# A graph network on one core: key rows spread by TensorE, a ring of eight, clearing by half blocks

**Profiler page.** How to read it: one execution, slowest core, us unless ns; L and a number is a source line. 1 busy time by engine, 2 the same in 40 slices (tenths; PEclk the granted TensorE clock), 3 DMA queues, 4 the chain that set the end, 5 groups by cost and what they waited for, 6 DMA issues and landing times.

```text
span 4357.7 us, 88025 instructions
## 1 busy us (share of the span) xinstructions
PE 3135.5 (72%) x26717; PEld 2897.3 (66%) x26717; DVE 2516.4 (58%) x11482; ACT 2144.4 (49%) x3978; POOL 2351.1 (54%) x2044
## 2 busy tenths in 40 slices
PE   4555555333333466666997739967999999999999
PEld 3344333222222356565996739867999999999999
DVE  6766666444444799997222223487666555555444
ACT  1222222111111355555996739855555666666665
POOL 3677777777777888888888888422111000000111
PEclk8555555555555799998998869999999999999999
DMA  4999997555555799995996759834666777777887
GB/s 130 347 380 360 370 366 207 140 139 141 133 136 139 175 234 233 234 233 107 232 254 151 188 96 229 220 100 142 226 228 230 233 255 258 242 254 255 259 278 228
DMA packets 628725, 954.67 MB, mean 219 GB/s; under 512 B 192650, under 2 KB 451057, under 8 KB 623152
## 3 DMA queue, kind: packets, MB, share of 16 engines
q1 hardware_dynamic: 451824, 840.25, 59.9%
q0 software_dynamic: 171904, 107.02, 14.8%
q10 hardware_dynamic: 4544, 1.77, 0.2%
HBM read 754.44 MB, written 194.32 MB: 218 GB/s over the span
## 4 chain that ended last, share of the span: by engine, by line
POOL 36%; PE 34%; issue 12%; DMA 11%; DVE 5%; SPq 1%; ACT 0%; POOLq 0%; DVEq 0%; ACTq 0%
PE ps L1091 29%; POOL adj L723 24%; POOL rows L715 13%; DMA adj<-count,place 4%; DMA spare_sum<-key_list 2%; DMA rows<-table,src_of 2%; DMA h_rows<-rows 2%; PE ps L1133 1%; PE ps L1145 1%; PE ps L1142 1%; PE ps L1106 1%; DVE summed_f L1525 0%; DVE norm_d L1572 0%; DMA x<-in_x 0%; PE ps L1119 0%
## 5 line engine op out<-in xcount | busy, mean ns | idle before, releaser
L1091 PE MATMUL ps<-tab,wide 128*128 128x256 f32 x14945 | 1936.3, 287 | 153.1 <-DVE summed_f L1525 128.9
L1091 PEld LDWEIGHTS ps<-tab,wide 128*128 128x128 f32 x14945 | 1840.2, 192 | 159.8 <-DVE summed_f L1525 131.9
L901 ACT CAST wide<-pieces 128x896 fp32r<-128x896 f16 x1497 | 1344.3, 938 | 538.3 <-PE ps L1091 381.9
L723 POOL DMA_INDIRECT adj<-count,place x832 | 1314.7, 1580 | 259.9 <-issue 241.0
L715 POOL DMA_INDIRECT rows<-table,src_of x880 | 844.6, 960 | 317.9 <-issue 256.4
L1657 DVE CAST wide<-pieces 128x896 fp32r<-128x896 f16 x603 | 368.6, 624 | 250.2 <-PE ps L1091 249.2
L757 POOL DMA_DIRECT2D out<-x_rows x49 | 26.7, 544 | 888.0 <-DVE x_rows L1622 880.2
L1337 DVE SCALAR_TENSOR_TENSOR same<-spare_sum,key,ps 128x128 bf16<-128x128 f32 x832 | 281.8, 340 | 367.8 <-DMA spare_sum<-key_list 367.8
L1011 PE MATMUL ps<-dst_mlp,onehot_t 128*128 x2640 | 364.7, 232 | 155.5 <-DVE pre L1373 83.9
L1025 PE MATMUL ps<-weight_parts,onehot_b 128*128 128x4 bf16 x880 | 132.7, 184 | 423.9 <-DVE weight_parts L1400 406.4
L1011 PEld LDWEIGHTS ps<-dst_mlp,onehot_t 128*128 128x128 bf16 x2640 | 274.8, 104 | 235.3 <-issue 177.4
(11 more groups left out here) (256 smaller groups left out, 3900.1 us busy)
## 6 DMA issues: line engine op xcount, KB each, us to landing
pieces<-adj SPq DMA_DIRECT2D x527, 448.0 KB
pieces<-adj SPq DMA_DIRECT2D x297, 672.0 KB
h_rows<-rows SPq DMA_DIRECT2D x220, 256.0 KB
rows<-h_rows SPq DMA_DIRECT2D x220, 256.0 KB
spare_sum<-key_list SPq DMA_DIRECT2D x104, 512.0 KB, 6.2
pieces<-adj SPq DMA_DIRECT2D x155, 224.0 KB
onehot_list<-onehot_b SPq DMA_DIRECT2D x220, 128.0 KB
low_row<-low_list SPq DMA_DIRECT2D x220, 128.0 KB
```

What stands on the lines that cost most here:

```text
L723: nc.gpsimd.indirect_dma_start(out=adj[:, :], out_offset=bass.IndirectOffsetOnAxis(ap=place[:, k:k + 1], axis=0), in_=count16[:, k:k + 1], ...
L901: nc.scalar.copy(to, of).then_inc(cast_act, 1)
L1091: last = nc.tensor.matmul(ps_sum[u % 3], wide[:, t % SUB_RING, c - c0, :], tab[q % 2][:, c, :, :].rearrange("p t d -> p (t d)"), start=(c ...
```

**Starting point.**

| what | value |
|---|---|
| median of 3 runs | 4357.37 us |
| the profiled execution, its span | 4359.4 us, 4357.7 us |
| busy of the span: PE, DVE, ACT, POOL | 3135.5, 2516.4, 2144.4, 2351.1 us |
| gathers (L715), 880 | 844.6 us busy, 960 ns each; 256.4 us of issue gaps |
| gathers that waited for `pre` | 12.5 us in 12 waits, the longest 9.1 us |
| scatters (L723), 832 | 1314.7 us busy, 1580 ns each; 241.0 us of issue gaps |
| comparisons (L1337), 832 | 281.8 us busy; 367.8 us idle ahead of them, for key rows from HBM |
| key rows loaded | 104 transfers of 512 KB |
| 200 to 650 us | DMA share 1.03, 369 GB/s, PE clock 0.50 |
| 1000 to 1300 us | DMA share 0.55, 137 GB/s, PE clock 0.50 |
| 2650 to 3500 us | PE busy 778.99 of 850 us, clock 1.00 |

**Reference program.**

```python
h = jnp.maximum(_layernorm(x), 0.0)
# L0: a weight for each edge from a small MLP on both ends, then a normalized sum
edge_feat = jnp.concatenate([h[row], h[col]], axis=-1)
w = sigmoid(gelu(edge_feat @ mlp_w1 + mlp_b1) @ mlp_w2 + mlp_b2)
deg = segment_sum(w with 1 for loops, col)
out = segment_sum((h @ conv_w)[row] * (dinv[row] * w * dinv[col])[:, None], col) + conv_b
x = x + out
# L1, L2, L3: sums over the same edges without edge weights
agg = segment_sum(m[src], dst)        # six times, between dense layers
```

**Change tried.** Key rows no longer go through HBM: for each tile TensorE transposes the tile's key column, broadcast over 128 columns, into PSUM, four tiles to a bank and three banks in turn, and VectorE compares from there. The transpose of all keys, its copy, the store of `key_list` and the 104 loads go. The ring of gathered rows has eight places instead of six. The clearing of a block is issued as two halves at two successive groups instead of at one. Some semaphores are shared.

```diff
-RING = 6
+RING = 8
+KEY_BATCH = 4
+KEY_RING = 3
+ZERO_C = 25
-        zero16 = sb("zero16", [P, DB * P], f16, early)
+        zero16 = sb("zero16", [P, ZERO_C * P], f16, early)
+        ps_key = [ps[:, b * BANK:(b + 1) * BANK].rearrange("p (t e) -> p t e", t=KEY_BATCH) for b in (2, 3, 7)]
...
+        def zeroings(w, half):
+            c0, c1 = (0, ZERO_C) if half == 0 else (ZERO_C, DB)
+            return [(a, b) for a, b in ((c0, w), (w + 1, c1)) if a < b] if c0 <= w < c1 else [(c0, c1)]
...
-            sp.wait_ge(key_rows_set, 1)
-            sp.dma_start(key_list.rearrange("(c p) j -> p c j", p=P), key_rows[:, :, :]).then_inc(keys_stored, 16)
-            sp.wait_ge(keys_stored, 16)
-            for g in range(3):
-                for n in runs_begun(g):
-                    load_keys(sp, n)
             sp.wait_ge(zero_set, 2)
             for g in range(GROUPS):
                 rows_gathered(sp, g)
...
-                for n in runs_begun(g + 3) if g + 3 < GROUPS else ():
-                    load_keys(sp, n)
                 w = g // 2
-                if g % 2 == 0 and w < DB:
-                    if w > 0:
-                        sp.dma_start(adj_rows[w, :, 0:w * P], zero16[:, 0:w * P]).then_inc(zeroed, 16)
-                    sp.dma_start(adj_rows[w, :, w * P:(w + 1) * P], ident16[:, :]).then_inc(zeroed, 16)
-                    if w < DB - 1:
-                        sp.dma_start(adj_rows[w, :, (w + 1) * P:DB * P], zero16[:, 0:(DB - 1 - w) * P]).then_inc(zeroed, 16)
-                elif g % 2 == 0 and w < BLOCKS:
-                    sp.dma_start(adj_rows[w, :, 0:DB * P], zero16[:, :]).then_inc(zeroed, 16)
+                if w < BLOCKS:
+                    for c0, c1 in zeroings(w, g % 2):
+                        sp.dma_start(adj_rows[w, :, c0 * P:c1 * P], zero16[:, 0:(c1 - c0) * P]).then_inc(zeroed, 16)
+                    if g % 2 == 0 and w < DB:
+                        sp.dma_start(adj_rows[w, :, w * P:(w + 1) * P], ident16[:, :]).then_inc(zeroed, 16)
...
             pe.wait_ge(keys_set, 1)
-            for c in range(TC):
-                last = nc.tensor.transpose(ps_keys[:, c * P:(c + 1) * P], key[:, c * P:(c + 1) * P], ident[:, :])
-            last.then_inc(keys_turned, 1)
+            pe.wait_ge(first_parts, MC)
+            pe.wait_ge(node_taken, MC)
+            batches = [0]
+            def spread_keys(g):
+                while batches[0] * KEY_BATCH < min(COLS, COLS * (g + 2) // GROUPS):
+                    b = batches[0]
+                    batches[0] += 1
+                    after(pe, compared, KEY_BATCH * (b - KEY_RING + 1))
+                    for i in range(KEY_BATCH):
+                        t = b * KEY_BATCH + i
+                        last = nc.tensor.transpose(ps_key[b % KEY_RING][:, i, :], key[:, t:t + 1].to_broadcast([P, P]), ident[:, :])
+                    last.then_inc(keys_spread, 1)
+            spread_keys(-1)
...
-            pipeline(GROUPS, [(4, sum_degrees), (1, dst_half), (0, turn_onehots)])
+            pipeline(GROUPS, [(4, sum_degrees), (1, dst_half), (0, turn_onehots), (0, spread_keys)])
...
-            dve.wait_ge(keys_turned, 1)
-            nc.vector.tensor_copy(key_rows[:, :, :].rearrange("p c j -> p (c j)"), ps_keys).then_inc(key_rows_set, 1)
-            link(nc.vector.tensor_copy(ps_weight, first_weight[:, :, :]))
...
-                if r == 0:
-                    dve.wait_ge(key_row_in[n % KEYS], 16 * (n // KEYS + 1))
+                if t % KEY_BATCH == 0:
+                    dve.wait_ge(keys_spread, t // KEY_BATCH + 1)
                 after(dve, compared, t - 1)
-                nc.vector.scalar_tensor_tensor(same[r % 2][:, 0:1, :], key_row[:, n % KEYS, r:r + 1, :], key[:, t:t + 1],
-                                               ps_weight[:, CROSS - 1:CROSS, :], ALU.is_equal, ALU.mult,
+                nc.vector.scalar_tensor_tensor(same[r % 2][:, 0:1, :], ps_key[t // KEY_BATCH % KEY_RING][:, t % KEY_BATCH:t % KEY_BATCH + 1, :], key[:, t:t + 1],
+                                               first_weight[:, CROSS - 1:CROSS, :], ALU.is_equal, ALU.mult,
```

More of the change, by code:

```diff
@@ L26 @@
 KEPT = 4
-KEYS = 3
+KEY_BATCH = 4
+KEY_RING = 3
 NORMS = 4
@@ L158, in build @@
     edge_list = [nc.dram_tensor(n, (TPAD, P), i32, kind="Internal").ap() for n in ("src_list", "dst_list")]
-    key_list = nc.dram_tensor("key_list", (KPAD, P), f32, kind="Internal").ap()
     adj = nc.dram_tensor("adj", (BLOCKS * P << ROW_BITS, 1), f16, kind="Internal").ap()
@@ L208, in build @@
         assert at + P <= DB * P // 2
-        key_row = room[:, 0:KEYS * RUN].rearrange("p (r t e) -> p r t e", r=KEYS, t=RUN_TILES)
-        assert KEYS * RUN <= DB * P // 2
         slots = sb("slots", [P, SLOT_RING, P], f32r)
@@ L280, in build @@
         dst_nat = weight
-        key_rows = place_n[:, :].bitcast(f32).rearrange("p (c j) -> p c j", c=TC)
         with ExitStack() as turned:
@@ L339, in build @@
             "p r (s e) -> p r s e", s=S)
-        ps_weight = ps[:, 2 * BANK:2 * BANK + CROSS * P].rearrange("p (t e) -> p t e", t=CROSS)
+        ps_key = [ps[:, b * BANK:(b + 1) * BANK].rearrange("p (t e) -> p t e", t=KEY_BATCH) for b in (2, 3, 7)]
         ps_mlp = ps[:, 4 * BANK:6 * BANK].rearrange("p (r s m) -> p r s m", r=2, m=MH)
@@ L353, in build @@
         ps_runs = ps_changes
-        ps_keys = ps[:, 4 * BANK:4 * BANK + KPAD]
         ps_carry_b = ps[:, 6 * BANK:6 * BANK + SLOTS]
@@ L382, in build @@
         steps_set = sem("steps_set")
-        x_in = [sem(f"x_in{k}") for k in range(len(X_PIECES))]
+        x_in = [sem(f"x_in{k}") for k in range(2)]
         node_weights_in = sem("node_weights_in")
@@ L387, in build @@
         roots_set = sem("roots_set")
-        node_own = sem("node_own")
         node_fed = sem("node_fed")
@@ L413, in build @@
         low_stored = sem("low_stored")
-        inverses_split = sem("inverses_split")
         inverses = sem("inverses")
@@ L427, in build @@
         keys_set = sem("keys_set")
[L428 to L431, removed]
+        keys_spread = sem("keys_spread")
         deduped = sem("deduped")
@@ L492, in build @@
         CLEARING = 20
-        ZEROINGS = 3 * DB - 2 + len(SETS) + 1
+        def zeroings(w, half):
+            c0, c1 = (0, ZERO_C) if half == 0 else (ZERO_C, DB)
+            return [(a, b) for a, b in ((c0, w), (w + 1, c1)) if a < b] if c0 <= w < c1 else [(c0, c1)]
+        ZEROINGS = sum(len(zeroings(w, half)) for w in range(BLOCKS) for half in range(2)) + DB + 1
         block = ctx.enter_context(nc.Block())
@@ L505, in counted @@
             return range(COLS * g // GROUPS, COLS * (g + 1) // GROUPS)
[L507 to L514, removed]
         def windows(g, engine):
@@ L573, in _ @@
             for k, (b0, b1) in enumerate(X_PIECES):
-                sp.dma_start(x[:, b0:b1, :], a["x"][b0 * P:b1 * P, :].rearrange("(b p) d -> p b d", p=P)).then_inc(x_in[k], 16)
+                sp.dma_start(x[:, b0:b1, :], a["x"][b0 * P:b1 * P, :].rearrange("(b p) d -> p b d", p=P)).then_inc(x_in[k // 2], 16)
             sp.wait_ge(pads_set, 3)
@@ L623, in _ @@
                 sp.wait_ge(onehot_kept[j], 16 * len(range(j, GROUPS, HELD)))
-            sp.wait_ge(inverses_split, 1)
+            sp.wait_ge(inverses, PARTS + 3)
             for g in range(GROUPS):
@@ L837, in weigh @@
                 last.then_inc(onehots, 1)
-            act.wait_ge(inverses_split, 1)
+            act.wait_ge(inverses, PARTS + 3)
             for g in range(GROUPS):
@@ L1050, in _ @@
             pe.wait_ge(degrees_set, 1)
-            pipeline(GROUPS, [(4, sum_degrees), (1, dst_half), (0, turn_onehots)])
+            pipeline(GROUPS, [(4, sum_degrees), (1, dst_half), (0, turn_onehots), (0, spread_keys)])
             add_no_degrees(False)
-            pe.wait_ge(inverses_split, 1)
+            pe.wait_ge(inverses, PARTS + 3)
             pipeline(GROUPS, [(0, spread_inverses), (2, sum_rows)])
@@ L1208, in invert_roots @@
                 link(nc.vector.reciprocal(node_rstd[:, b0:b1], node_rstd[:, b0:b1]))
-            for k in range(2):
-                dve.wait_ge(x_in[k], 16)
+            dve.wait_ge(x_in[0], 32)
             node_stats_of(0)
@@ L1214, in _ @@
             nc.vector.tensor_copy(tile_of[:, :], ps_tile_t).then_inc(tile_of_set, 1)
-            dve.wait_ge(x_in[2], 16)
-            dve.wait_ge(x_in[3], 32)
+            dve.wait_ge(x_in[1], 48)
             node_stats_of(1)
@@ L1420, in _ @@
             link(nc.vector.tensor_copy(inv_parts[:, 1, :], inv_left[:, :]))
-            nc.vector.tensor_tensor(inv_parts[:, 2, :], inv_left[:, :], inv_parts[:, 1, :], ALU.subtract).then_inc(inverses_split, 1)
+            nc.vector.tensor_tensor(inv_parts[:, 2, :], inv_left[:, :], inv_parts[:, 1, :], ALU.subtract).then_inc(inverses, 1)
             nc.vector.tensor_scalar(carry_of[0:SLOTS, :], chunk_iota[0:SLOTS, 0, :], -float(P), carry_p[0:SLOTS, 0:1], ALU.mult, ALU.add)
```

**Estimate beforehand.** The prediction took GpSimd's gathers and scatters to bound the kernel from the edge stage to the last scatter. Removing the one 9.1 us gap gave 4357.4 - 9.1 = 4348.3 us, likeliest 4348 us, range 4336 to 4359 us.

**After the run.** Slower: a run takes 0.57% more time than it did.

The change makes the kernel slower: 4382.39 us (median of 8 runs) against 4358.22 us of the kernel before in the same comparison, a ratio of 1.0057 with a 95% interval of 1.0046 to 1.0068.

A forecast was written before the change was run, and what follows sets the result against it.

The forecast's parts named there:

- TensorE's gates for the scattered sets: TensorE's idle waits of 68.18 us and then 3.19 us for scattered sets; both were to move with the scatters.
- GpSimd sets the pace from the first gather to the last scatter: From edge stage to last scatter, GpSimd issues 880 gathers and 832 scatters; four gathers take 5.0 us.
- taking the key rows off the DMA queues wins nothing by itself: Edge stage, 200 to 650 us: DMA engines full but no gather waits, so removing 54 MB does not by itself shorten GpSimd's stream.
- quieter queues: Less DMA traffic was to leave a little more to gain than to lose around 4348 us; no separate size given.
- The gap of 9.13 us at group 6: Gather group 6 waits 9.13 us for VectorE's `pre`, behind comparisons awaiting keys through HBM; it should vanish.
- a shift reaches the end in full: The 9.1 us won at the gathers was to carry through scatters and TensorE's later waits to the kernel's end.
- TensorE's work comes to 4.0 us a group, under GpSimd's 5.0: Edge stage: 2.85 us of existing work plus an estimated 1.15 us of transposes (0.30 us each) per group.
- The stated way to end slower: Transposes do not overlap, `pre` is held beyond the ring, 122 groups take 5.3 us: about 4385 us; slower had chance 0.08.
- 10 us of head start: At the gathers, a ring of eight places lets GpSimd run two groups, 10 us, further ahead.

**Why the prediction was wrong.**

The forecast was 4348 us, a gain of 9.1 us; the kernel became slower by 24.2 us (4382.39 against 4358.22 us).

**Main cause.** TensorE spreads the keys of group g+1 only behind its products and the turn of the one-hots of group g, and VectorE interleaves its comparisons for group g+1 with the steps that make the weights which TensorE needs ahead of its next products. So the two engines wait for each other in turn: in one round read from the trace VectorE stood still for 2.39 us and then TensorE for 2.35 us. A group takes 5.48 us instead of GpSimd's 5.0 (73 gathers in 100 us instead of 80, from 300 to 600 us), GpSimd waits 43.2 us for `pre` (8.9 us before), and TensorE's gates for the scattered sets and the end come 28 to 30 us later in the traces. With the keys spread one group further ahead, and nothing else changed, the kernel took 4341.99 us, 0.9977 of the kernel before, with 80 gathers in 100 us and 0.1 us of waits ahead of the comparisons.

**GpSimd sets the pace from the first gather to the last scatter, and taking the key rows off the DMA queues wins nothing by itself:** the second half is right, the first held for the kernel before and not for the kernel after, where the loop of TensorE and VectorE set the pace; all its 43.2 us of waiting for `pre` lie between 200 and 750 us. The rate fell from 369 to 290 GB/s between 200 and 650 us, and a gather took 957 ns against 960. With the ring and the clearing alone the ratio was 0.9983 (0.9973 to 0.9992), with the whole change and the keys spread one group further ahead 0.9977 (0.9967 to 0.9987): no gain from quieter queues can be told apart from none. From the first gather to the first scatter the two traces show 628.8 and 628.0 us.

**The gap of 9.13 us at group 6 vanishes, and a shift reaches the end in full:** right, both. With the ring and the clearing alone GpSimd came from its first gather to its first scatter 8.2 us sooner and the kernel took 6.6 us less (3.5 to 11.8 by the interval of the ratio), near the 9.1 us of the gap. The ring was not needed for it once the keys came from TensorE: with six places in the changed kernel no wait for `pre` was longer than 2.3 us. The shift in the other direction was carried through as well, 30.05 us at one gate, 27.71 us at the next, 27.9 us at the end.

**TensorE's work comes to 4.0 us a group, under GpSimd's 5.0, so the transposes are off the path:** here it failed. They are on the path: a round over TensorE and VectorE took 5.52 us in the mean. The size was about right. The estimate was 0.30 us for each transpose at the half clock and 1.15 us a group; the 832 took 220.3 us, 0.26 us each and 1.0 us a group. But a comparison of busy sums asks only whether each engine has room, and both had: TensorE was busy 290.67 and VectorE 280.25 of 450 us. It does not ask in which order the engines need each other. The code told that order: `spread_keys` stands last in the stage list, behind the sums that wait for VectorE's weights, the products of the destination half and the turn, and its limit `g + 2` ends exactly with the keys that VectorE needs next. In the trace the products, the turn and the transposes start at 305.60, 307.21 and 307.69 us, one behind the other, and VectorE's comparison at 308.58 us. The Trainium skill, "TensorE: Matmul & The Clock Gate", section "Step-by-step: what each phase is for", says that only weight loads are pulled ahead and that "MATMULs themselves stay in program order"; the trace agrees. Exchanging only the order of the turn and the transposes brought the time to 4348.47 us, a ratio of 0.9992.

**The stated way to end slower:** TensorE holds `pre` back beyond the ring, a group takes 5.3 us, and the time is 4385 us, with a chance of 8% for slower. The outcome came within 3 us of it, and `pre` was indeed held back. That the transposes do not overlap is also what the trace shows, for VectorE stands still while they run; but it names no reason, and they are not bound to stand there: with the keys spread one group further ahead they are as many and as long, and no comparison waits for them. That the number fits so well is partly luck. A group lost 0.48 us, not 0.3, and the sum left out that the ring's head start hides part of the loss; the two errors went opposite ways. The chance was too small, since the added dependence was judged by TensorE's room alone.

**The ring was given 10 us of head start:** right as a size, and too little for the loss. With six places in the changed kernel the time was 4390.06 us, ratio 1.0084 against 1.0057, and GpSimd waited 9.6 us more for `pre`. But a head start is spent once, while the loop is slower by 0.48 us in each of the 122 groups ahead of the scatters: 59 us as an estimate, of which 43.2 us were left as waits.

**What to carry to other kernels.**

When work moves from a DMA queue to an engine that is in the pipeline already, add up the loop and not only the busy time: follow each semaphore round through all engines until it comes back, and compare that sum with the pace of the engine that sets the time. Work that another engine consumes in the next iteration belongs ahead of the producer's waits, or one iteration further ahead; here one more group of lead needed no more room and turned 1.0057 into 0.9977. When a view names who ended a wait, check in the code which count the wait asks for: the chain named `pre` ahead of TensorE's products, and the one that they need had ended 5.9 us earlier. A deeper ring moves a start-up gap out of the way, but it cannot carry a steady deficit.

**What the runs showed that was not expected.**

DMA queues at a share of 1.03 to 1.05 did not hold the gathers up at all: GpSimd issued 80 gathers in 100 us at 386 GB/s, and 80 at 312 GB/s. The DMA share on the page looked like the limit of the stage and was not.

VectorE's waits for keys are nearly as long in the kernel that lost nothing as in the one that lost: between 200 and 650 us 137.8 us for key rows from HBM before, 163.0 us for TensorE's transposes after. Only the second cost time. In the kernel before, SyncE issued the loads of key rows behind the gathered rows of a group, so VectorE was held to GpSimd's pace and not below it: its `pre` ended 14.2 us ahead of the gather that needed the place, in the mean of the groups 45 to 109. In the kernel after, the waits were part of the loop, and the gather followed `pre` by 0.42 us. The two totals alone do not tell them apart, but the chain of waits does.
